# Feed-forward half of a batched language-model layer: a batch's maxima turned one step later, contraction halves set among the expansions, rounding moved behind the taps

**Profile.** One profiled execution on the slowest core, in us unless ns is written; L12 is line 12 of the kernel. 1 busy time (PEld: TensorE's weight loads), 2 busy tenths in 40 slices (PEclk: granted clock), 3 DMA queues, 4 the chain that ended last, 5 costly groups with the idle time before them and its releaser, 6 DMA issues.

```text
span 251.9 us, 4462 instructions
## 1 busy us (share of the span) xinstructions
PE 234.6 (93%) x1513; PEld 147.3 (58%) x1521; DVE 213.1 (85%) x374; ACT 203.0 (81%) x355; POOL 164.2 (65%) x155
## 2 busy tenths in 40 slices
PE   8788899999999999999999999999999999998884
PEld 5543577777877777657566353454545545363563
DVE  4788889898878787584799998998999999899876
ACT  3765765868686868889999999998989989899720
POOL 5034523689898897596855779959195591937950
PEclk9999999999999999999999999999999999999999
DMA  6900000004040404031031004040202020020044
GB/s 170 396 5 3 1 0 3 1 0 86 0 83 4 85 0 86 0 61 24 3 60 23 3 0 86 3 83 5 78 4 83 4 76 7 3 83 0 30 165 144
DMA packets 22231, 12.28 MB, mean 49 GB/s; under 512 B 17232, under 2 KB 21584, under 8 KB 21952
## 3 DMA queue, kind: packets, MB, share of 16 engines
q1 hardware_dynamic: 22208, 11.99, 18.0%
HBM read 3.60 MB, written 4.19 MB: 31 GB/s over the span
## 4 chain that ended last, share of the span: by engine, by line
ACT 26%; DVE 25%; PE 23%; issue 13%; POOL 9%; DMA 1%; ACTq 1%; SPq 1%; POOLq 0%; another core or an unknown queue 0%; DVEq 0%
PE bank L414 8%; POOL pre L1113 7%; DVE r L1421 7%; ACT hid L849 5%; ACT xn L737 4%; ACT pre L826 4%; ACT hid L857 4%; PE bank L511 3%; PE bank L391 3%; DVE pre L1411 3%; DVE stats L1279 2%; POOL st L1060 2%; DVE bank L1247 2%; ACT wa L817 1%; PE bank L567 1%
## 5 line engine op out<-in xcount | busy, mean ns | idle before, releaser
L511 PE MATMUL bank<-xs_t,w1t 128*128 128x512 f16 x256 | 60.4, 379 | 1.3 <-DVE pre L1411 0.5
L1113 POOL TENSOR_TENSOR pre<-pre,wa 128x511 f32<-128x511 f32 x24 | 29.9, 1272 | 32.1 <-DVE pre L1411 32.1
L511 PEld LDWEIGHTS bank<-xs_t,w1t 128*128 128x128 f16 x256 | 23.5, 98 | 29.0 <-DVE pre L1411 2.1
L1053 POOL TENSOR_TENSOR hid<-hid,count 128x1024 f32<-128x1024 f32 x15 | 35.1, 2362 | 7.4 <-ACT hid L715 7.4
L1411 DVE SCALAR_TENSOR_TENSOR pre<-bank,cws,pre 128x511 f32<-128x511 f32 x48 | 33.8, 739 | 3.6 <-ACT pre L826 3.4
L826 ACT ACTIVATE pre<-bank,cb,cws 128x512 f32<-128x512 f32 x48 | 35.5, 800 | 0.9 <-PE bank L511 0.4
L1421 DVE TENSOR_REDUCE r<-hid 128x512 f32<-128x4096 f32 x8 | 35.3, 4411 | 1.0 <-ACT hid L857 1.0
L391 PEld LDWEIGHTS bank<-v_blk,hid 128*128 128x128 f32 x256 | 31.0, 192 | 5.7 <-DVE y_norm L1267 3.3
L849 ACT ACTIVATE hid<-pre 128x1024 f32<-128x1024 f32 x24 | 28.6, 1196 | 4.9 <-POOL pre L1113 4.8
L391 PE MATMUL bank<-v_blk,hid 128*128 128x68 f32 x256 | 31.6, 274 | 0.7 <-DVE y_norm L1267 0.6
L414 PE MATMUL bank<-wp,y_t 128*128 128x256 f32 x128 | 32.0, 380 | 0.0
(11 more groups left out here) (162 smaller groups left out, 496.6 us busy)
## 6 DMA issues: line engine op xcount, KB each, us to landing
out<-h SPq DMA_DIRECT2D x7, 512.0 KB, 2.9
hid<-in_w SPq DMA_DIRECT2D x2, 1024.0 KB, 7.8
wa<-in_w_attn SPq DMA_DIRECT2D x1, 768.0 KB, 4.7
wp<-in_w_proj SPq DMA_DIRECT2D x1, 256.0 KB, 9.0
out<-h SPq DMA_DIRECT2D x1, 256.0 KB, 2.2
out<-h SPq DMA_DIRECT2D x2, 128.0 KB, 2.1
shared<-in_emb SPq DMA_DIRECT2D x1, 128.0 KB, 2.2
r<-in_ck SPq DMA_DIRECT2D x2, 64.0 KB, 2.6
```

The source lines that it names most:

```text
L511: mm = nc.tensor.matmul(bank[c % 4][:, :], w1t[:, j, c * P:(c + 1) * P], xs_t[:, b, a, :, j, :], start=(j == 0 and a == 0), stop=(j == DC ...
L1053: nc.gpsimd.tensor_tensor(e, e, count[:, r:r + 1, :].broadcast_to([P, 2, T]), ALU.mult).then_inc(s["weighted"], 1)
L1113: nc.gpsimd.tensor_tensor(pre[:, c % 4, 1:T], pre[:, c % 4, 1:T], side[SIDE.index(c)][:, 1:T], ALU.add).then_inc(side_added[c], 1)
```

**Starting point.**

| what | before |
|---|---|
| time, median of 3 | 253.06 us (253.05 to 253.28) |
| profiled execution: time / its span | 253.73 us / 251.9 us |
| TensorE (PE) busy | 234.6 us (93%) |
| VectorE (DVE) busy | 213.1 us (85%) |
| ScalarE (ACT) busy | 203.0 us (81%) |
| GpSimd (POOL) busy | 164.2 us (65%) |
| L1421 `find_top`, one a batch | 4411 ns each |
| L1411 `right_outer`, six a batch | 739 ns each |
| L1113 `add_side` on GpSimd, four a batch | 1272 ns each |
| L849 SiLU of two chunks, three a batch | 1196 ns each |
| L826 middle tap, six a batch | 800 ns each |
| chain that ended last, by engine | ACT 26%, DVE 25%, PE 23%, issue 13%, POOL 9% |

**Computes.**

```python
def act_quant(x):
    scale = 127.0 / jnp.clip(jnp.max(jnp.abs(x), axis=-1, keepdims=True), 1e-05)
    return jnp.clip(jnp.round(x * scale), -128, 127) / scale
...
h = bit_linear(x, w1)                                # 256 -> 1024
h = depthwise_conv1d(h.transpose(0, 2, 1), conv_w, conv_b)   # 3 taps along the tokens
h = h.transpose(0, 2, 1)
h = jax.nn.silu(h)
return bit_linear(h, w2)                             # 1024 -> 256, h quantised by its row maximum
...
h = h + _L0_attn_ref(_layernorm(h, axis=-1), L0_attn_w_attn, L0_attn_w_proj)
h = h + _L0_ffn_ref(_layernorm(h, axis=-1), L0_ffn_w1, L0_ffn_conv_w, L0_ffn_conv_b, L0_ffn_w2)
```

**Change tried.** No instruction on tiles is added or taken away, but for the short runs of filler matmuls: a run of 10 is moved and a run of 8 is gone. The per-engine lists are reordered. VectorE in the step and at its end:

```diff
             def feed(i, par):            # VectorE
                 live = stages(i)
-                if live[2]:
-                    right_outer(i + 2, 4)
-                    right_outer(i + 2, 5)
-                if live[1]:
-                    for q in range(1, HC // 2):
-                        round_hidden(i + 1, 1 - par, q)
-                if live[3]:
+                if live[3]:
+                    left_outer(i + 3, 0)
                     left_outer(i + 3, 1)
-                    left_outer(i + 3, 0)
+                    right_outer(i + 3, 0)
                     right_outer(i + 3, 1)
-                    right_outer(i + 3, 0)
                 if live[2]:
                     find_top(i + 2, par)
                 if live[3]:
-                    right_outer(i + 3, 2)
-                    right_outer(i + 3, 3)
+                    for c in range(2, 5):
+                        right_outer(i + 3, c)
+                if live[1]:
+                    round_hidden(i + 1, 1 - par, 1)
+                if live[3]:
+                    right_outer(i + 3, 5)
+                if live[1]:
+                    round_hidden(i + 1, 1 - par, 2)
+                    round_hidden(i + 1, 1 - par, 3)
                 if live[2]:
                     hidden_scale(i + 2, par)
...
-            for i in range(B - 2):
+            for i in range(B - 3):
                 feed(i, i % 2)
+            for q in range(1, HC // 2):
+                round_hidden(B - 2, 0, q)
+            find_top(B - 1, 1)
+            hidden_scale(B - 1, 1)
```

TensorE (in the step, then at its end):

```diff
                 if live[1]:
-                    convolve(i + 1)
-                if live[-1]:
-                    contract(i - 1, 1 - par, 1)
-                else:
-                    pe.wait_ge(s["h1_ready"], 2 * B)
-                    keep_warm(10, bank[6])
+                    turn_top(i + 1)
+                if live[3]:
+                    expand(i + 3, 0)
+                    expand(i + 3, 1)
                 if live[2]:
-                    for c in range(2, 6):
-                        expand(i + 2, c)
+                    convolve(i + 2)
+                if live[1]:
+                    spread_scale(i + 1, 1 - par)
                 if live[0]:
                     contract(i, par, 0)
-                if live[1]:
-                    turn_top(i + 1)
-                if i == 0:
-                    keep_warm(8, bank[7])
-                if live[2]:
-                    expand(i + 2, 6)
-                    expand(i + 2, 7)
-                if live[1]:
-                    spread_scale(i + 1, 1 - par)
-                if live[3]:
-                    expand(i + 3, 0)
-                    expand(i + 3, 1)
+                if live[3]:
+                    for c in range(2, 5):
+                        expand(i + 3, c)
+                if live[0]:
+                    contract(i, par, 1)
+                if live[3]:
+                    for c in range(5, 8):
+                        expand(i + 3, c)
...
-            convolve(B - 1)
-            contract(B - 3, 1, 1)
```

ScalarE (in the step; the loop now runs once more, and the last two `silu_last` and half of `put_o` that stood behind it are in it), then GpSimd:

```diff
                 live = stages(i)
+                if live[-1]:
+                    put_o(i - 1, 1 - par, 1)
+                if live[2]:
+                    silu(i + 2, par, 2)
                 if live[3]:
+                    middle_tap(i + 3, 0)
                     middle_tap(i + 3, 1)
-                    middle_tap(i + 3, 0)
                 if live[2]:
                     silu_last(i + 2, par, 0)
+                    silu(i + 2, par, 1)
                     silu_last(i + 2, par, 1)
+                if live[1]:
+                    copy_scale(i + 1)
                 if live[0]:
                     output_scale(i, par)
-                    put_o(i, par, 0)
...
-                if live[2]:
-                    copy_scale(i + 2)
-                if live[3]:
-                    silu(i + 3, 1 - par, 1)
-                    silu(i + 3, 1 - par, 2)
+                if live[0]:
+                    put_o(i, par, 0)
```

```diff
                 if live[3]:
-                    for c in range(2, 6):
-                        add_side(i + 3, c)
-                if i < B - 4:
+                    add_side(i + 3, 2)
+                    add_side(i + 3, 4)
+                    add_side(i + 3, 5)
+                    add_side(i + 3, 3)
+                if live[0]:
                     finish(i)
-                round_pooled(i + 2, par)
+                if live[2]:
+                    round_pooled(i + 2, par)
```

More of the change, by code:

```diff
@@ L605, in feed @@
                     expand(i + 3, 1)
+                if live[2]:
[3 more added lines that the diff above has]
+                if live[0]:
+                    contract(i, par, 0)
+                if live[3]:
[6 more added lines that the diff above has]
+                        expand(i + 3, c)
             gather_values(B - 2, 0, 0)
@@ L610, in _ @@
             gather_values(B - 2, 0, 1)
-            expand(0, 0)
+            for c in range(3):
+                expand(0, c)
             gather_values(B - 2, 0, 2)
-            expand(0, 1)
+            expand(0, 3)
             turn_y(B - 2, 0, 0)
-            expand(0, 2)
-            expand(0, 3)
             gather_values(B - 2, 0, 3)
             expand(0, 4)
+            expand(0, 5)
             turn_y(B - 2, 0, 1)
-            expand(0, 5)
             project(B - 2, 0)
+            project(B - 2, 1)
             expand(0, 6)
@@ L624, in _ @@
             expand(0, 7)
-            project(B - 2, 1)
+            gather_values(B - 1, 1, 1)
             expand(1, 0)
-            gather_values(B - 1, 1, 1)
+            gather_values(B - 1, 1, 2)
             expand(1, 1)
-            gather_values(B - 1, 1, 2)
+            turn_y(B - 1, 1, 0)
             convolve(0)
             gather_values(B - 1, 1, 3)
+            project(B - 1, 0)
             expand(1, 2)
-            turn_y(B - 1, 1, 0)
-            for c in range(3, 6):
+            turn_y(B - 1, 1, 1)
+            expand(1, 3)
+            expand(1, 4)
+            project(B - 1, 1)
+            for c in range(5, 8):
                 expand(1, c)
-            turn_y(B - 1, 1, 1)
-            project(B - 1, 0)
-            expand(1, 6)
             turn_top(0)
-            project(B - 1, 1)
-            spread_scale(0, 0)
-            expand(1, 7)
             expand(2, 0)
             expand(2, 1)
+            convolve(1)
+            expand(2, 2)
+            spread_scale(0, 0)
+            for c in range(3, 6):
+                expand(2, c)
+            pe.wait_ge(s["h1_ready"], 2 * B)
+            keep_warm(10, bank[6])
+            expand(2, 6)
+            expand(2, 7)
             for i in range(B - 2):
                 feed(i, i % 2)
-            convolve(B - 1)
-            contract(B - 3, 1, 1)
             contract(B - 2, 0, 0)
@@ L884, in feed @@
                 live = stages(i)
+                if live[-1]:
+                    put_o(i - 1, 1 - par, 1)
+                if live[2]:
+                    silu(i + 2, par, 2)
                 if live[3]:
+                    middle_tap(i + 3, 0)
                     middle_tap(i + 3, 1)
-                    middle_tap(i + 3, 0)
                 if live[2]:
                     silu_last(i + 2, par, 0)
+                    silu(i + 2, par, 1)
                     silu_last(i + 2, par, 1)
+                if live[1]:
+                    copy_scale(i + 1)
                 if live[0]:
                     output_scale(i, par)
-                    put_o(i, par, 0)
                 if live[3]:
+                    left_tap(i + 3, 2)
+                    middle_tap(i + 3, 2)
+                    left_tap(i + 3, 3)
+                    left_tap(i + 3, 4)
                     silu(i + 3, 1 - par, 0)
-                    left_tap(i + 3, 2)
-                    left_tap(i + 3, 3)
-                    middle_tap(i + 3, 2)
                     middle_tap(i + 3, 3)
-                    left_tap(i + 3, 4)
+                    middle_tap(i + 3, 4)
                     left_tap(i + 3, 5)
-                if live[0]:
-                    put_o(i, par, 1)
-                if live[3]:
-                    middle_tap(i + 3, 4)
                     middle_tap(i + 3, 5)
@@ L919, in _ @@
             middle_tap(0, 0)
+            middle_tap(0, 1)
+            left_tap(0, 2)
             layer_norm(B - 3, 3)
-            middle_tap(0, 1)
-            put_yt(B - 2, 0)
-            left_tap(0, 2)
             middle_tap(0, 2)
             left_tap(0, 3)
+            put_yt(B - 2, 0)
+            middle_tap(0, 3)
             silu(0, 0, 0)
             left_tap(0, 5)
[L928 to L931, removed]
             put_yt(B - 2, 1)
             left_tap(0, 4)
+            scale_up(B - 3)
+            middle_tap(0, 4)
+            middle_tap(0, 5)
+            put_h1(B - 2, 0)
+            round_up(B - 3, 0)
+            put_h1(B - 2, 1)
             round_up(B - 3, 1)
-            middle_tap(0, 4)
-            put_h1(B - 2, 0)
+            copy_chunk(0, 0)
```

(148 more changed lines are left out.)

2 lines of the change are left out of this document (removed).

**Forecast.** A loop across engines was taken to bound the full steps, ScalarE the passage, and roundings waiting for a late scale copy the end. 253.06 - 1.4 - 1 + 4.3 = 255.0 us, stated as 254.9, range 252.9 to 256.5.

**Outcome.** The edit cost 0.95% of the run time.

The changed kernel takes 255.59 us (median, 255.55 to 255.77) against 253.06 us (253.0 to 253.28): 1.0095 times as long, 95% interval 1.0081 to 1.0109. It is 2.5 us slower.

What follows compares the result with a forecast made beforehand.

Steps and rivals of the forecast that it cites:

- The end: From batch 6's reduction to batch 7's: SiLU to 13.3 us, then scale copy and three roundings, 17.3 instead of 12.97, plus 4.3.
- The passage between attention and the steps: Stretch before the full steps, ScalarE's: a 0.6 us scale copy moves behind the third reduction, some idle closes, minus 1 us.
- The full steps: Four distances between the reductions of batches 2 and 6: 0.35 us off each, minus 1.4 us.
- the loop: In a full step: reduction, taps, rounding, GpSimd's add, SiLU and hand-overs in one chain, some 14.7 to 14.8 us.
- no engine needs more than 14.3 us: In a full step: claimed limit on any single engine's own work, below the 14.7 to 14.8 us chain.
- Behind the last reduction: From the last reduction to the kernel's end: nothing changes.

**Why the prediction was right.**

The forecast was slower, 254.9 us with a range of 252.9 to 256.5; 255.59 us was measured. It had four terms.

The end, forecast at plus 4.3 us. This is the main cause of the slowdown. In the old order the last reduction to maxima, that of batch 7, began 12.97 us after the one of batch 6; I expected 17.3, with the three VectorE roundings of batch 6 ahead of it, which need a scale that ScalarE copies only after the last SiLU. The trace has 17.07: plus 4.10. One thing the forecast's wording hides: those roundings stood ahead of that reduction in the old order as well, but ran from 231.72 to 235.21 us, while ScalarE was still at the SiLUs, and VectorE then waited another 0.98 us. In the new order batch 5's roundings have that place, and batch 6's start at 234.64 us, behind the last SiLU and the copy. VectorE's work between the two reductions grew by three roundings, 3.4 us, and its idle time from 1.45 to 2.22 us.

Three edits show it. With the three roundings left out of the changed kernel (and the turn of the last maxima put ahead of a contraction half) the last two reductions were 13.41 instead of 17.07 us apart, and the kernel took 253.11 us. With only the scale copy moved ahead of the last SiLUs it took 254.74 instead of 255.59 us. With only that copy moved behind the last SiLU in the old kernel the two reductions were 16.60 us apart instead of 12.97, and the kernel took 258.29 us instead of 253.00; 1.7 us of that lie behind the last reduction, where TensorE's granted clock had fallen to 0.50; in the changed kernel it stays at 1.00.

The passage between attention and the steps, forecast at minus 1 us, from ScalarE being busy nearly throughout, one scale copy of 0.6 us less ahead of the third reduction, and some idle time closed: measured minus 1.03 from the last score maximum to that reduction. ScalarE's work there fell by 0.68 us and its idle time by 0.35, which fits the forecast. Only the sum was forecast, though: up to the second reduction the passage became 0.89 us longer, and from there to the third 1.92 us shorter. That it came out so near the 1 us is in part luck, since how much idle time would close was a guess; no run took the passage apart.

The full steps, forecast at minus 0.35 us each and minus 1.4 in all: measured minus 0.51 in all, 0.13 each. This is the term that was mis-sized. I closed the loop over VectorE: SiLU, middle tap, two left and two right taps, reduction, 14.7 to 14.8 us (the parts as listed come to 14.65). In the trace VectorE has made those taps 14.6 us after its reduction began (205.97 to 220.58 us) and then waits 0.39 us more for ScalarE. ScalarE's list, behind its wait for GpSimd at 215.76 us (9.79 us after the reduction's start), goes on with SiLU, two middle taps, a last SiLU, another SiLU and the second last SiLU, to 220.74 us. That is 9.79 + 4.98 us, and the 0.23 us to the next reduction's start make the 15.00. This is read from the trace; no run changed ScalarE's order in the full steps. The timeline of ScalarE in the changed kernel:

```profile
215.76 1.19 ACT L849 ACTIVATE hid<-pre 128x1024 f32<-128x1024 f32 x1 [0.66 <-POOL pre L1108]
217.03 1.45 ACT L826 ACTIVATE pre<-bank,cb,cws 128x512 f32<-128x512 f32 x2
218.38 0.74 ACT L857 ACTIVATE hid<-bank,cb 128x512 f32<-128x512 f32 x1
218.99 1.16 ACT L849 ACTIVATE hid<-pre 128x1024 f32<-128x1024 f32 x1
220.01 0.73 ACT L857 ACTIVATE hid<-bank,cb 128x512 f32<-128x512 f32 x1
```

The forecast also had it that no engine needs more than 14.3 us in a step. TensorE was busy for 14.66 of 15.10 us before and for 14.42 of 15.00 us after.

Behind the last reduction I forecast nothing, and plus 0.05 us was measured.

Between them, the terms give plus 2.6 us against my plus 1.9; the steps' gain was 0.9 us too large, the end's cost 0.2 us too large. The idea that the contraction halves, set apart among the expansions, hold the taps up and make the kernel slow is ruled out: with them together the kernel took 258.01 us, 2.4 more.

**What to carry to other kernels.**

Work that trails one step further behind in a software pipeline is not gone: it leaves the stretches ahead and stands in the last one, where less is left to overlap it. Here three roundings, 3.4 us of VectorE's work, left a stretch in which ScalarE was the busier engine and entered one in which the last reduction waited for VectorE; the passage and the steps together gained 1.5 us, and the last stretch lost 4.1. Count the last stretch by itself, from one closing instruction to the next, and look in it for work ahead of the instruction that everything later waits for, and for a wait on an engine that gets to it last.

Where two lists both lead to a step's closing instruction, sum both, as far as that instruction; the shorter sum is a bound, not the step.

And before a wait is shortened at the end of a kernel, look at what moves with it: with the three roundings left out the last reduction came 3.6 us sooner, but 1.2 us of it was lost, as the spread of the scale now stood behind a contraction half; with that half put behind the spread, 1.2 us was lost again, as two stores met at the end.

**What the hardware showed that I had not expected.**

A late rounding can cost TensorE's clock. In the old kernel with one scale copy moved behind the last SiLU, TensorE was idle for 4.06 us, the granted clock was 0.50 (1.2 of 2.4 GHz) in the 4.40 us after it, and 32 matmuls took 6.17 us where they took 3.65: 1.7 us on top of 3.6. In the changed kernel with the contraction halves together it fell to 0.50 as well, after an idle time of 2.12 us only: it was 1.00 while TensorE stood idle and 0.50 from 241 to 244 us, after about 1 us of the next matmuls. That fall is not in every execution: the mean clock was 0.993 in two of the four (258.09 and 258.29 us) and 1.00 in the others (257.39 and 257.92 us). In the changed kernel TensorE was idle for 1.56 us at the same place, and the clock stayed at 1.00. The Trainium skill ("TensorE: Matmul & The Clock Gate", section "What's actually happening") names 1.2 GHz as the idle and 2.4 GHz as the busy level; the granted clocks of 0.50 and 1.00 here agree with it.

Two stores of 512 KB that meet share what one of them can use alone. Together they moved about 345 GB/s, with the DMA engines' share at 1.03. With only the three roundings left out, where the two lie apart, the first of them alone reached 344 GB/s in one microsecond, with the share at 1.02. So the kernel's end waits for both: with the roundings left out and the contraction half behind the spread, the last computing instructions began 3.63 us earlier than in the changed kernel, and the time fell by 2.3 us.
